# Moving one batch's layer-norm statistics from LSTM step 10 to step 0 of a software pipeline

**Trace summary.** How to read it: one execution, slowest core, us unless ns; L and a number is a source line. 1 busy time by engine, 2 the same in 40 slices (tenths; PEclk the granted TensorE clock), 3 DMA queues, 4 the chain that set the end, 5 groups by cost and what they waited for, 6 DMA issues and landing times.

```text
span 714.2 us, 11719 instructions
## 1 busy us (share of the span) xinstructions
PE 672.6 (94%) x3860; PEld 586.2 (82%) x3860; DVE 509.9 (71%) x1241; ACT 325.3 (46%) x715; POOL 80.6 (11%) x64
## 2 busy tenths in 40 slices
PE   7989999799999999999999999999999999999975
PEld 7768888688898889988998799888988988988434
DVE  6767675777478766876677767867687568687675
ACT  5326345434444444444544454453544454532925
POOL 1030021022102030113002300202010002010000
PEclk8999999899999999999999999999999999999997
DMA  8730000000000100000000100010000000002408
GB/s 311 223 75 1 1 1 1 0 1 1 1 1 0 60 1 1 1 31 31 0 0 0 59 0 0 0 59 0 1 2 1 1 1 1 1 1 86 150 0 235
DMA packets 25561, 23.95 MB, mean 34 GB/s; under 512 B 2224, under 2 KB 19504, under 8 KB 25520
## 3 DMA queue, kind: packets, MB, share of 16 engines
q1 hardware_dynamic: 23360, 22.81, 9.9%
q10 hardware_dynamic: 2160, 0.61, 0.5%
HBM read 15.03 MB, written 8.39 MB: 33 GB/s over the span
## 4 chain that ended last, share of the span: by engine, by line
issue 56%; PE 24%; DVE 10%; POOL 5%; ACT 2%; DMA 1%; SPq 0%; POOLq 0%; DVEq 0%; ACTq 0%
PE bank L909 4%; PE bank L911 3%; PE bank L910 3%; PE bank L986 3%; PE bank L971 3%; PE bank L972 3%; POOL norm L347 2%; PE bank L937 2%; POOL rstd L408 2%; DMA xa<-adj_t_dram 1%; ACT cell_tanh L482 1%; DVE rec L693 1%; PE bank L964 1%; DVE cell L682 1%; ACT gate L477 1%
## 5 line engine op out<-in xcount | busy, mean ns | idle before, releaser
L477 ACT ACTIVATE gate<-bank,bias 128x258 f32<-128x258 f32 (+1 forms) x392 | 171.6, 505 | 209.7 <-PE bank L911 209.0
L909 PE MATMUL bank<-state_hi,wih_hi 128*128 128x258 f32 (+1 forms) x392 | 122.2, 312 | 8.6 <-DVE state_lo L590 5.2
L911 PE MATMUL bank<-state_hi,wih_lo 128*128 128x258 f32 (+1 forms) x392 | 118.3, 302 | 0.0
L910 PE MATMUL bank<-state_lo,wih_hi 128*128 128x258 f32 (+1 forms) x392 | 118.0, 301 | 0.0
L971 PE MATMUL bank<-adj_hi,y_hi 128*128 128x512 f32 x256 | 102.2, 399 | 0.4 <-DVE y_hi L588 0.4
L972 PE MATMUL bank<-adj_lo,y_hi 128*128 128x512 f32 x256 | 101.5, 397 | 0.0
L693 DVE TENSOR_TENSOR rec<-gate,cell_tanh 128x258 f32<-128x258 f32 (+1 forms) x104 | 56.2, 540 | 55.7 <-ACT cell_tanh L482 55.7
L909 PEld LDWEIGHTS bank<-state_hi,wih_hi 128*128 128x128 f32 x392 | 74.4, 190 | 13.9 <-DVE state_lo L590 6.0
L482 ACT ACTIVATE cell_tanh<-cell 128x258 f32<-128x258 f32 (+1 forms) x112 | 50.6, 451 | 74.4 <-DVE cell L682 54.3
L910 PEld LDWEIGHTS bank<-state_lo,wih_hi 128*128 128x128 f32 x392 | 74.6, 190 | 2.9 <-issue 0.2
L911 PEld LDWEIGHTS bank<-state_hi,wih_lo 128*128 128x128 f32 x392 | 74.4, 190 | 0.0
(11 more groups left out here) (157 smaller groups left out, 1233.6 us busy)
## 6 DMA issues: line engine op xcount, KB each, us to landing
hidden_scratch<-hb SPq DMA_DIRECT2D x16, 256.0 KB, 2.0
hidden<-hidden_scratch SPq DMA_DIRECT2D x4, 1024.0 KB, 9.0
out_dram<-xa SPq DMA_DIRECT2D x16, 256.0 KB, 3.1
xa<-adj_t_dram SPq DMA_DIRECT2D x7, 512.0 KB, 8.9
xa<-x_dram SPq DMA_DIRECT2D x7, 512.0 KB, 7.7
xa<-x_dram SPq DMA_DIRECT2D x2, 256.0 KB, 3.8
h<-adj_t_dram SPq DMA_DIRECT2D x1, 512.0 KB, 11.4
whh_first_stage<-whh_t_dram SPq DMA_DIRECT2D x2, 256.0 KB, 11.5
```

What stands on the lines that cost most here:

```text
L477: act.activation(gate[:, q, st.own], gate_ps[q][:, 0:n], ACT.Tanh if q == CELL else ACT.Sigmoid, bias=bias[:, (st.p - 1) * GATES + q:(st.p ...
L909: pe.matmul(bank, a_hi, b_hi, start=first, stop=False)
L910: pe.matmul(bank, a_hi, b_lo, start=False, stop=False)
L911: return pe.matmul(bank, a_lo, b_hi, start=False, stop=last)
```

**Old kernel.**

| what | value |
|---|---|
| median of 3 runs | 716.42 us (716.38 to 718.1) |
| profiled execution, its time | 716.12 us |
| profiled execution, span of its instructions | 714.2 us |
| TensorE matmuls busy | 672.6 us, 94% of the span |
| VectorE busy | 509.9 us, 71% |
| ScalarE busy | 325.3 us, 46% |
| GpSimd busy | 80.6 us, 11% |
| mean granted TensorE clock | 0.985 of full speed |

**Task.**

```python
x, adj: (8, 1024, 128), (1024, 1024) f32
h = max(layernorm(x), 0)
h = relu(adj @ (h @ Wg0 + bg0)); h = relu(adj @ (h @ Wg1 + bg1))     # per batch
for p in 1..4:                                   # 1024 // p windows of p rows
    last = lstm_last(Wih[p-1], Whh[p-1], bih[p-1] + bhh[p-1], windows(h, p))
    h[:, p-1::p] = last
x = x + h
h = max(layernorm(x), 0)
agg = A_hat @ h                                  # A_hat from adj + I and its degrees
x = x + batchnorm(relu(batchnorm(agg @ W1.T + b1)) @ W2.T + b2)
```

**Patch.** The 16 operations of `ln_moments_of(coming, 0)` (eight `bn_stats`, eight `bn_aggr`) are issued by VectorE behind the states of step 0 and no longer behind those of step 10. The first two periods keep their places (steps 9 and 10). `coming` exists up to the seventh period, so five periods are touched. No other engine's code changes.

```diff
@@ vector engine, stage(), in the loop over k @@
                     if k == (12 if front is not None else 11) and back is not None:
                         hidden_stats(back)
-                    if k == (9 if start else 10) and coming is not None:
+                    if k == (9 if start else 10 if second else 0) and coming is not None:
                         if start:
                             dve.wait_ge(x_second_in, 16)
                         if second:
                             dve.wait_ge(x_rest_in, 16 * (B - 2))
                         ln_moments_of(coming, 0)
```

**Outcome.** Run time went up by 3.3%.

The changed kernel took 739.39 us (median of 6 runs, 738.12 to 741.46) against 716.4 us (median of 6, 714.38 to 718.23): a ratio of 1.0326, 95% interval 1.0309 to 1.0343. It is slower by 23.0 us; 738 us had been predicted, in a range of 724 to 745 us.

The account below looks back on a forecast made before the run. TensorE was taken to bound the middle periods; 1.5 us of lateness plus 1.5 and 1.7 us of blocking make 4.7 us a period, 23.5 us in five, less a little in the third: 738 us, between 724 and 745 us.

Parts of the forecast that it names:

- VectorE is late from step 0 on: VectorE from step 0: late by 2.3 us, of which about 1.5 us a period reach step 8.
- GpSimd blocks two VectorE operations of step 8: VectorE's step 8 beside GpSimd's layer norm: forget product loses about 1.5 us, cast of rec about 1.7 us.
- TensorE has no slack against this chain: Chain behind step 8: TensorE already waits for it, so the whole delay of 4.7 us a period counts.
- The 0.34 us that the prediction read as TensorE's wait: TensorE at 389.72, behind LSTM step 8: taken as a wait of 0.34 us for rec_lo.
- The sum: Lateness and two blocked operations: 1.5 + 1.5 + 1.7 = 4.7 us a period, 23.5 us in five.
- What step 10 and 11 win was hidden already: VectorE's steps 10 and 11: the time won there was hidden before, so it gives nothing back.
- less a little in the third: Third period: loses a little less, having no aggregation behind it to fill TensorE; no size given.

**Why the prediction was right.**

The main cause of the 23.0 us is that GpSimd's layer norm of the next batch, released early by the early statistics, runs beside VectorE's LSTM step 8 and blocks it; TensorE waits for what step 8 makes. With only GpSimd held back, and the statistics still at step 0, the kernel took 721.42 us instead of 739.39 us; with only three such GpSimd operations (subtraction, root, multiplication) added to the kernel before at that place, it took 735.8 us against 715.79 us.

- **That VectorE is late from step 0 on** was right, the term a little large. 1.5 us a period had been forecast to reach step 8. The first operation of step 8 came 1.1 us later, counted from the cell of step 0 (37.0 us before, 386.10 - 349.09; 38.1 us after, 400.50 - 362.39). Alone, with GpSimd held back, it costs 5.6 us in all (721.42 against 715.79 us), seen by TensorE as a wait of 0.87 us for the residual at step 2 of each middle period. So TensorE pays for it already there: the last of its input products of step 9, ahead of the wait for `rec_lo`, starts 1.1 us later too (40.26 us behind the cell of step 0 before, 41.36 us after).
- **That GpSimd blocks two VectorE operations of step 8** was right in place and size. The forecast was 1.5 and 1.7 us; the forget product (`cell<-cell,gate`) took 2.22 us and the cast of `rec` 1.94 us, and their parts of the chain grew by 1.7 us (start of cand to start of the sum, 1.04 to 2.75 us) and 1.6 us (start of cast to start of `rec_lo`, 0.38 to 1.97 us). With GpSimd's multiplication alone held back the cast took 0.34 us again and the kernel 726.2 us.
- **That TensorE has no slack against this chain** was right: the recurrent products of step 9 start 4.4 us later (40.6 us behind the cell of step 0 before, 389.72 - 349.09; 45.0 us after, 407.42 - 362.39), 1.1 us by the lateness and 3.3 us by the new wait for `rec_lo`. 4.7 us had been forecast. The 0.34 us that the prediction read as TensorE's wait were its weight load's; its matmuls had no listed wait there, which made the slack no larger.
- **The sum ended one step too early**, and that is the step that failed. The prediction added up the lateness and the two blocked operations and put everything behind TensorE's wait at nothing. Three terms were missing there. First, the granted clock falls from 1.00 to 0.50 within the wait of 3.35 us and stays there for about 6 us, which lengthens the matmuls from the recurrent products to the end of the first hidden product by 2.6 us (3.6 us, 389.72 to 393.30, before; 6.2 us, 407.42 to 413.58, after). Second, the rest of the stretch to step 10 gets 1.1 us shorter (4.02 to 2.95 us), as a wait of 0.77 us for `unsplit` goes; the whole stretch grows by only 1.5 us (7.60 to 9.11 us). With the wait filled by 14 matmuls on constants in the fourth to seventh period the clock stayed at 1.00 there, the stretch was 7.60 us and the kernel took 735.02 us instead of 739.39 us. The third term is the next point.
- **"What step 10 and 11 win was hidden already"** was wrong. Before the change GpSimd's multiplication had stopped a VectorE cast there, and TensorE had waited for it:

```profile
407.66 1.87 DVE L588 CAST rec_hi<-rec 128x258 fp32r<-128x258 f32 x1
...
```

```profile
410.05 0.39 PE L909 MATMUL bank<-rec_hi,whh_hi 128*128 128x258 f32 x1 [0.59 <-DVE rec_lo L590]
```

This wait is gone after the change; the stretch from step 10 to the next step 0 is 0.85 us shorter (26.79 us, 397.32 to 424.11, before; 25.94 us, 416.53 to 442.47, after).

A middle period thus costs 4.4 + 1.5 - 0.85 = 5.1 us more, which is what two starts of GpSimd's subtraction one period apart give: 82.0 us (393.37 to 475.37) against 76.9 us (378.97 to 455.91). Four such periods are 20.2 us; from the subtraction of the third period, where TensorE's wait for `rec_lo` is 2.05 us and the clock held, to that of the fourth it is 3.0 us more (79.48 against 76.52 us). The forecast of 4.7 us in each of five periods, less a little in the third, came close to the total in part by luck: the slow clock (+1.5 us) and the relief of steps 10 to 12 (-0.85 us), both missing, partly cancel.

The two causes taken one at a time fit together: 5.6 us for the lateness (statistics early, GpSimd held back) and 20.0 us for GpSimd's work (three operations added to the kernel before) make 25.6 us. In the second kernel the wait of about 0.6 us at step 12 stays (four middle periods, 2.4 us), in the changed kernel it goes, which leaves 23.2 us. The match with 23.0 us is no better than its terms: their intervals are 3.8 to 6.9 us and 17.1 to 22.1 us.

The blocking agrees with the Trainium skill, "SBUF — State Buffer", section "Who interferes with whom": a VectorE operation with two SBUF inputs contends with a GpSimd operation that reads SBUF, a cast can run in a two-port mode and then contends with GpSimd as well, and the one that was issued later is fully blocked. The traces agree for the subtraction and the multiplication (2.22 and 1.94 us instead of 0.52 and 0.34 us). They differ for GpSimd's root of 128x8 elements, which ran from 402.74 to 404.64: VectorE's sum `cell<-cell,cand` at 403.25 and its product `rec` at 404.32, both with two SBUF inputs, took their usual 0.52 us. There the measurement decides.

**What to carry to other kernels.**

Making something earlier also releases whoever waited for it. Before moving an operation, follow its consumer to the wait that then ends last, and look at what runs beside it there: here 2.3 us a period moved on VectorE cost 5.6 us over the whole kernel, and GpSimd's 5.7 us of work a period, released early by it, cost some 18 us. A new wait of TensorE should be priced with the clock behind it as well, and a wait in the old place that vanishes should be credited.

**What the hardware showed beyond the forecast.**

- The granted clock fell to half behind waits of quite different length: in all four middle periods behind 3.35 us in the changed kernel, and in two of four behind 1.75 us with only the multiplication held back. In the third period a wait of 2.05 us left it at 1.00 in the profile of the changed kernel; behind the same wait, in the kernel whose later waits were filled with 14 matmuls, it fell to 0.50 and the first matmul of 344 columns took 0.66 instead of 0.42 us. With the three GpSimd operations added to the kernel before, the clock stayed at half for about 3 us behind the 3.35 us wait in two periods and for over 6 us in the other two. So the same wait is dearer in one period than in another, and no single length tells it here. The Trainium skill, "TensorE: Matmul & The Clock Gate", section "HAM oscillation — how this bites in real kernels", describes the same pattern of a wait with half-speed matmuls behind it; the traces agree in kind (0.49 us for 344 columns instead of 0.32 us).
- The slow clock is partly free where the next thing TensorE needs is late as well: 2.6 us of slower matmuls cost 1.5 us.
- An f32 matmul of 128x128 on constants appears as two records of 0.11 us each (30 made 60, 6.86 us), so a filler has to be sized from a trace.
